# Routed experts: weights kept whole in SBUF, or fetched block by block by a register's address

### What does this kernel compute?

```python
def _L1_ffn_ref(hidden, router_w, expert_bias, gate_w, up_w, down_w, shared_gate_w, shared_up_w, shared_down_w):
    flat = hidden.reshape(-1, Dd)                      # 896 x 256
    logits = flat @ router_w.T                         # E = 32
    scores = jnp.sqrt(jax.nn.softplus(logits))
    _, idx = jax.lax.top_k(scores + expert_bias, K)    # K = 4
    topv = jnp.take_along_axis(scores, idx, axis=1)
    topv = topv / (topv.sum(axis=-1, keepdims=True) + 1e-20)
    probs = jnp.zeros((T, E), flat.dtype).at[jnp.arange(T)[:, None], idx].set(topv)

    def body(acc, xs):
        wg, wu, wd, p = xs
        return (acc + p[:, None] * _clamped_swiglu(flat, wg, wu, wd), None)
    out, _ = jax.lax.scan(body, jnp.zeros_like(flat), (gate_w, up_w, down_w, probs.T))
    return out + _clamped_swiglu(flat, shared_gate_w, shared_up_w, shared_down_w)
...
    x = x + jnp.tanh(g_ffn[1]) * _L1_ffn_ref(_layernorm(x, axis=-1), ...)
```

### Which lines change?

The router's four small tables move into the object that close_heads loads from, ahead of the shared expert's weights, with a semaphore in common; the load of the 32 routed experts is gone. In mix_experts there are six buffers for one expert's weights each. SP reads a block's expert number into a register and loads the weights by DMA from an address made from it, once the block six before has left its last product; TensorE waits for that load and has fixed addresses. The whose table, before 32 operations on GpSimd that compare and multiply, is compared on VectorE in 4 operations, in turn with the here table, and multiplied on GpSimd in 4. The final gathers have a buffer of their own.

```diff
@@ -1703,34 +1703,34 @@
 class ExpertWeights:
-    PARTS = 4
-    def __init__(self, sc, weights_in):
-        self.weights_in = weights_in
+    def __init__(self, sc, weights_in, router_wT, expert_bias, ident_in, plan_in):
+        self.weights_in, self.small_in = weights_in, (router_wT, expert_bias, ident_in, plan_in)
+        self.ident = sc.sb("ident", [128, 128])
+        self.plan = sc.sb("plan", [128, sum(PLAN.values())])
+        self.router = sc.sb("router", [128, CH, E])
+        self.bias = sc.sb("bias", [TT, E])
+        self.small_loaded = sc.sem("small_ld")
         self.shared = sc.sb("shared", [128, WCOLS])
-        self.routed = sc.sb("routed", [128, E * WCOLS])
-        self.shared_loaded, self.loaded = sc.sem("sh_ld"), sc.sem("ld")
+        self.shared_loaded = sc.sem("sh_ld")
     def load(self, sp):
+        router_wT, expert_bias, ident_in, plan_in = self.small_in
+        sp.dma_start(self.ident[:, :], ident_in).then_inc(self.small_loaded, 16)
+        sp.dma_start(self.router[:, :, :], router_wT.rearrange("(c p) e -> p c e", p=128)).then_inc(self.small_loaded, 16)
+        sp.dma_start(self.bias[:, :], expert_bias.partition_broadcast(TT)).then_inc(self.small_loaded, 16)
+        sp.dma_start(self.plan[:, :], plan_in).then_inc(self.small_loaded, 16)
         sp.dma_start(self.shared[:, :], self.weights_in[0]).then_inc(self.shared_loaded, 16)
-        n = E // self.PARTS
-        for k in range(self.PARTS):
-            sp.dma_start(self.routed[:, k * n * WCOLS:(k + 1) * n * WCOLS].rearrange("p (e w) -> p e w", w=WCOLS),
-                         self.weights_in[1 + k * n:1 + (k + 1) * n].rearrange("e p w -> p e w")).then_inc(self.loaded, 16)
-def mix_experts(nc, router_wT, expert_bias, ident_in, plan_in, xs, gate, xn_d, y_d, ew, out):
-    NX, NY, LAG = 8, 4, 4
+def mix_experts(nc, xs, gate, xn_d, y_d, ew, out):
+    NX, NY, NW, LAG = 8, 4, 6, 4
     with ExitStack() as ctx:
         sc = Scope(nc, ctx, "mx")
-        ident = sc.sb("ident", [128, 128])
-        plan = sc.sb("plan", [128, sum(PLAN.values())])
-        wr = sc.sb("wr", [128, CH, E])
-        eb = sc.sb("eb", [TT, E])
+        ident, plan, wr, eb = ew.ident, ew.plan, ew.router, ew.bias
         xn = sc.sb("xn", [TT, NTILE, D])
         xnT = sc.sb("xnT", [128, CH, NT])
         z, e, s2, p, pw, score, choice, keep, tie, cnt, cnt2 = (
...
@@ -1762,10 +1762,11 @@
-        yg = ew.routed[0:TT, 0:NPICK * D].rearrange("p (n k d) -> p n k d", n=NTILE, k=TOPK)
+        w = [sc.sb(f"w{k}", [128, WCOLS]) for k in range(NW)]
+        yg = sc.sb("yg", [TT, NTILE, TOPK, D])
@@ -1787,11 +1789,23 @@

         @block.sync
         def _(sp):
-            sp.dma_start(ident[:, :], ident_in).then_inc(loaded, 16)
-            sp.dma_start(wr[:, :, :], router_wT.rearrange("(c p) e -> p c e", p=128)).then_inc(loaded, 16)
-            sp.dma_start(eb[:, :], expert_bias.partition_broadcast(TT)).then_inc(b_loaded, 16)
-            sp.dma_start(plan[:, :], plan_in).then_inc(plan_loaded, 16)
+            def load_weights(b):
+                wait(sp, y_made, NTILE + b - NW + 1)
+                sp.dma_start(w[b % NW][:, :], ew.weights_in[bass.ds(experts[b], 1)].rearrange("e p w -> p (e w)")
+                             ).then_inc(w_loaded[b % NW], 16)
+
+            def expert(b):
+                return sp.value_load(expert_at[0:1, b:b + 1], min_val=1, max_val=E)
+
+            sp.wait_ge(ended, 2)
+            experts = []
+            for b in range(NW):
+                experts.append(expert(b))
+                load_weights(b)
             for b in range(NBLK):
+                if b + NW < NBLK:
+                    experts.append(expert(b + NW))
+                    load_weights(b + NW)
                 sp.wait_ge(y_kept, b + 1)
                 sp.dma_start(y_d[b * SLOT:(b + 1) * SLOT, :], y[b % NY][:, :]).then_inc(y_stored[b % NY], 16)
             for t in range(NTILE):
@@ -1821,12 +1835,10 @@
             for t in range(NTILE):
                 shared_clip(t)
                 shared_product(t)
-            pool.wait_ge(picked, 1)
-            tokens = plan[0:TT, plan_columns("token")]
+            tokens = plan[0:TT, plan_columns("token")].rearrange("p (n a) -> p n a", a=1).broadcast_to([TT, NTILE, NBLK])
             for k in range(TOPK):
-                for t in range(NTILE):
-                    pool.tensor_scalar(whose[:, k, t, :], plan[0:TT, plan_columns("block")], picks[2][:, t, k:k + 1],
-                                       tokens[:, t:t + 1], ALU.is_equal, ALU.mult).then_inc(whose_made, 1)
+                pool.wait_ge(here_made, 2 * k + 1)
+                pool.tensor_tensor(whose[:, k], whose[:, k], tokens, ALU.mult).then_inc(whose_made, 1)
             pool.wait_ge(x_stored, 16)
             pool.wait_ge(rows_kept, 1)
             for b in range(NBLK):
@@ -1844,7 +1856,7 @@

         @block.tensor
         def _(pe):
-            pe.wait_ge(loaded, 32)
+            pe.wait_ge(ew.small_loaded, 64)
             turn_tokens(pe, None, xn, xnT, t_ps, ident, xn_ready, turned, turn_kept, turn_kept)
             pe.wait_ge(turn_kept, 2 * CH)
             for t in range(NTILE):
@@ -1896,9 +1908,10 @@
             pe.matmul(small_ps[0:E, 4:5], experts_to16[:, :], size16[:, 0:1], start=True, stop=True).then_inc(placed, 1)
             pe.wait_ge(ended, 1)
             pe.matmul(small_ps[0:1, 64:64 + NBLK], ones16[0:E, 0:1], ended16[:, :], start=True, stop=True).then_inc(at_made, 1)
+            pe.wait_ge(ended, 2)
             for k in range(TOPK):
-                pe.wait_ge(here_made, k + 1)
-                pe.wait_ge(whose_made, NTILE * (k + 1))
+                pe.wait_ge(here_made, 2 * k + 2)
+                pe.wait_ge(whose_made, k + 1)
                 for t in range(NTILE):
                     mm = pe.matmul(row_ps[:, 0:NBLK], here[:, k, t, :], whose[:, k, t, :], start=k == t == 0,
                                    stop=k == TOPK - 1 and t == NTILE - 1)
@@ -1913,12 +1926,13 @@
                     mm = pe.transpose(t_ps[b % 2][:, c * SLOT:(c + 1) * SLOT], xg[b % NX][:, c * 128:(c + 1) * 128], ident[:, :])
                 mm.then_inc(x_turned, 1)

-            def gate_up(b, first):
+            def gate_up(b):
+                pe.wait_ge(w_loaded[b % NW], 16 * (b // NW + 1))
                 pe.wait_ge(x_kept, b + 1)
                 wait(pe, clipped, b - 1)
                 for c in range(CH):
                     mm = pe.matmul(gu_ps[b % 2][:, 0:HIDE], xT[b % 2][:, c * SLOT:(c + 1) * SLOT],
-                                   ew.routed[:, bass.ds(first + c * HIDE, HIDE)], start=(c == 0), stop=(c == CH - 1))
+                                   w[b % NW][:, c * HIDE:(c + 1) * HIDE], start=(c == 0), stop=(c == CH - 1))
                 mm.then_inc(gu_made, 1)

             def turn_products(b):
@@ -1926,28 +1940,22 @@
                 wait(pe, h_kept, b - 1)
                 pe.transpose(h_ps[b % 2][:, 0:SLOT], h[b % 2][:, :], ident[:, :]).then_inc(h_turned, 1)

-            def down(b, first):
+            def down(b):
                 pe.wait_ge(h_kept, b + 1)
                 wait(pe, y_kept, b - 1)
-                pe.matmul(y_ps[b % 2][:, 0:D], hT[b % 2][:, :], ew.routed[:, bass.ds(first + DOWN, D)], start=True, stop=True
+                pe.matmul(y_ps[b % 2][:, 0:D], hT[b % 2][:, :], w[b % NW][:, DOWN:WCOLS], start=True, stop=True
                           ).then_inc(y_made, 1)

-            pe.wait_ge(ended, 2)
-            pe.wait_ge(ew.loaded, 16 * ew.PARTS)
             pe.wait_ge(sh_kept, 2 * NTILE)
-            firsts = []
             for s in range(NBLK + LAG):
-                if s < NBLK and s % 8 == 0:
-                    firsts += [pe.value_load(expert_at[0:1, b:b + 1], min_val=0, max_val=(E - 1) * WCOLS)
-                               for b in range(s, min(NBLK, s + 8))]
                 if s < NBLK:
                     turn_rows(s)
                 if 1 <= s <= NBLK:
-                    gate_up(s - 1, firsts[s - 1])
+                    gate_up(s - 1)
                 if 3 <= s < NBLK + 3:
                     turn_products(s - 3)
                 if s >= 4:
-                    down(s - 4, firsts[s - 4])
+                    down(s - 4)

         @block.scalar
         def _(act):
@@ -2089,13 +2097,16 @@
             ch.link(dve.tensor_scalar(at, block_of, float(SLOT), None, ALU.mult))
             dve.tensor_tensor(slot, slot, at, ALU.subtract).then_inc(picked, 1)
             dve.wait_ge(picked, 1)
+            dve.wait_ge(at_made, 1)
+            dve.tensor_scalar(expert_at[:, :], small_ps[0:1, 64:64 + NBLK], float(E - 1), 1.0, ALU.min, ALU.add
+                              ).then_inc(ended, 1)
+            blocks = plan[0:TT, plan_columns("block")].rearrange("p (a b) -> p a b", a=1).broadcast_to([TT, NTILE, NBLK])
+            places = plan[0:TT, plan_columns("place")].rearrange("p (a s) -> p a s", a=1).broadcast_to([TT, NTILE, SLOT])
             for k in range(TOPK):
```

(25 more changed lines are left out.)

### Where does the old version spend its time?

How to read it: one execution, slowest core, us unless ns; L and a number is a source line. 1 busy time by engine, 2 the same in 40 slices (tenths; PEclk the granted TensorE clock), 3 DMA queues, 4 the chain that set the end, 5 groups by cost and what they waited for, 6 DMA issues and landing times. The chain is left out here.

```text
span 1968.5 us, 35276 instructions
## 1 busy us (share of the span) xinstructions
PE 1639.1 (83%) x12254; PEld 1321.0 (67%) x12254; DVE 1235.8 (63%) x3484; ACT 976.0 (50%) x1718; POOL 905.6 (46%) x813
## 2 busy tenths in 40 slices
PE   6899999999999988783479999999999986457780
PEld 5688888888888878772236666676677665346660
DVE  3387888888888844636136767677767774454333
ACT  3455555555555532411137777777777763113340
POOL 2374565456644400001357656775677530165326
PEclk9999999999999998896569999999999998667885
DMA  4623332332233134001001000010001002603333
GB/s 152 194 61 104 79 72 63 98 82 73 63 93 87 28 106 173 1 16 41 16 16 33 17 17 17 17 33 17 17 17 33 2 2 59 260 3 109 110 91 98
DMA packets 90054, 126.54 MB, mean 64 GB/s; under 512 B 11203, under 2 KB 71267, under 8 KB 89414
## 3 DMA queue, kind: packets, MB, share of 16 engines
q1 hardware_dynamic: 80038, 105.18, 18.0%
q0 software_dynamic: 4368, 11.41, 2.4%
q10 hardware_dynamic: 5520, 8.26, 1.2%
HBM read 99.60 MB, written 25.22 MB: 63 GB/s over the span
## 5 line engine op out<-in xcount | busy, mean ns | idle before, releaser
L533 ACT CAST a_pT_hi<-a_t 125x512 fp32r<-125x512 f32 x336 | 175.3, 595 | 276.8 <-PE a_t L482 276.8
L1557 DVE TENSOR_SCALAR_CACHE_REDUCE a_probs<-a_s 112x500 f32<-112x500 f32 (+1 forms) x384 | 246.1, 664 | 38.2 <-PE a_s L1389 37.8
L1412 PEld LDWEIGHTS a_t<-a_ident,a_probs 112*125 112x125 f32 x1536 | 204.7, 188 | 80.4 <-issue 52.3
L581 DVE CUSTOM_DVE_ANT_0 a_probs<-a_s,cx_mask_add 128x500 f32<-128x500 f32 x336 | 216.6, 673 | 50.0 <-issue 49.9
L1412 PE MATMUL a_t<-a_ident,a_probs 112*125 112x112 f32 x1536 | 240.3, 283 | 8.0 <-ACT a_pT L1489 5.6
L594 DVE TENSOR_TENSOR a_pT_lo<-a_t,a_pT_hi 125x512 fp32r<-125x512 f32 x336 | 210.8, 682 | 11.1 <-ACT a_pT_hi L533 10.8
L1585 DVE COPY a_pT<-a_t 125x448 f32<-125x448 f32 x192 | 119.6, 623 | 150.1 <-PE a_t L1412 149.9
L1497 ACT ACTIVATE a_probs<-a_probs,a_row_min 112x1484 f32<-112x1484 f32 x128 | 197.4, 1542 | 16.7 <-DVE a_row_min L1580 16.7
L555 ACT ACTIVATE a_probs<-a_probs,a_row_min 128x1500 f32<-128x1500 f32 x112 | 175.6, 1568 | 18.7 <-DVE a_row_min L586 18.7
L482 PEld LDWEIGHTS a_t<-a_ident,a_probs 128*125 128x125 f32 x1344 | 163.4, 187 | 12.0 <-ACT a_probs L555 3.8
L42 POOL TENSOR_TENSOR cx_cT_hi<-cx_rawT,cx_ones 128x1500 fp32r<-128x1500 f32 x16 | 43.0, 2689 | 277.5 <-DMA cx_raw<-in_ctx 277.5
(11 more groups left out here) (368 smaller groups left out, 3851.5 us busy)
## 6 DMA issues: line engine op xcount, KB each, us to landing
ew_routed<-in_expert_w SPq DMA_DIRECT2D x4, 3072.0 KB, 25.1
cx_rawT<-in_ctxT SPq DMA_DIRECT2D x16, 750.0 KB
cx_raw<-in_ctx SPq DMA_DIRECT2D x16, 750.0 KB
a_rawT<-in_ctxT SPq DMA_DIRECT2D x16, 750.0 KB, 4.2
y_d<-mx_y SPq DMA_DIRECT2D x59, 128.0 KB, 1.7
cx_q_raw<-q_d SPq DMA_DIRECT2D x16, 448.0 KB, 14.3
c_raw<-o_d SPq DMA_DIRECT2D x4, 1792.0 KB, 9.0
qT<-inv_d SPq DMA_DIRECT2D x16, 256.0 KB, 4.3
```

What stands on the lines that cost most here:

```text
L533: act.copy(pT_hi[unit][:, 4 * f:4 * f + 4, r * RT:(r + 1) * RT], t_ps[f][0:KT, :].rearrange("p (k t) -> p k t", t=RT)).then_inc(turn_hi, 1)
L581: ins = dve.tensor_tensor_reduce(probs[s % 2][:, keys], s_ps[c][:, 0:CK], cx.mask_add[p][:, keys], -SCALE, BIG, ALU.add, ALU.min, part_min ...
L1412: mm = pe.transpose(bank[0:KT, r * TT:(r + 1) * TT], probs[u % 2][:, r, TILE[j] * KT:(TILE[j] + 1) * KT], ident[0:TT, 0:TT])
L1557: dve.tensor_scalar(probs[p][:, r, first + lo:first + CK], s_ps[0:TT, r, lo:CK], -SCALE, BIG, ALU.mult, ALU.min, accum_out=part_min[:, p, ...
```

### What were the times without the change?

| what | us |
|---|---|
| median of 3 runs | 1967.46 |
| the profiled execution, its own time | 1970.67 |
| its span in the trace | 1968.5 |
| TensorE busy | 1639.1 (83%) |
| VectorE, ScalarE, GpSimd busy | 1235.8, 976.0, 905.6 |
| close_heads' projection on TensorE begins | 1668.09 |
| mix_experts begins on SP's queue | 1684.63 |
| TensorE begins the router's transposes (L806) | 1703.80 |
| the block loop begins and ends on TensorE | 1774.12 to 1918.7 |
| place table on VectorE (L2093), 4 operations | 1.23 each |

### Did it help?

Change in run time: -1.2%.

The changed kernel takes 1944.3 us, the median of 4 runs (1942.18 to 1949.76), against 1968.32 us for the kernel before in the same job: a ratio of 0.9877, 95% interval 0.9849 to 0.9905. That is 24 us less, where 45 us were forecast.

What follows compares the result with a forecast made beforehand. Only the last 300 us could move, with the layer norm, TensorE's table shares and the loop's DMA work as new limits. Savings of 14 us (router), 10 (token table) and 21 (loop) made 45: 1922 us, range 1896 to 1950.

Steps and rivals of the forecast that it cites:

- the three terms: In the last 300 us, from close_heads on: savings of 14 us in the router, 10 in the token table, 21 in the loop.
- The router, forecast 14 us: Start of mix_experts: small tables issued ahead of the weights save 11 us, plus 3 us for a less crowded start.
- the 11 us forecast for that term: Router: with small tables already there, VectorE's layer norm ends last, at about 1692 instead of TensorE's release at 1703.80.
- 3 us more for a start no longer crowded: Router: a further 3 us saved because the 12.6 MB of routed weights no longer crowd the start.
- The token table, forecast 10 us: Token table: replacing GpSimd's 32 small operations, 21.79 us of the chain, brings rows 8 to 12 us earlier, counted as 10.
- GpSimd works beside VectorE: Token table: VectorE needs about 2 us per choice while GpSimd works at the same time.
- the forecast's other limit: Token table: TensorE's four shares of 3.65 us, 14.6 us in all, become the limit unless its clock rises.
- The loop, forecast 21 us: Block loop: without register-read stops of 4.39 us a round, it falls from 145 to 124 us.
- the new limit is DMA, 2.0 us a block, with jitter 2.1: Block loop: 0.96 us of existing DMA work plus 1.03 us of weights per block sets the pace, 124 us in all.
- The rival that the forecast named: Block loop: loads landing after 8.7 us make 2.9 us steps, 171 us, kernel near 1970 us; slower given 0.05.
- the bad case: Block loop: landing time over three steps of buffer lead sets the pace, making the loop 26 us longer.
- the likely case: Block loop: DMA work sets the pace at 2.1 us a block with jitter, 124 us, a gain of 21 us.

### Why was the prediction right in direction and too high in gain?

The kernel became 24 us faster, inside the forecast range of 1896 to 1950 us but 22 us short of the forecast 1922 us. The main cause of the measured gain is the router's earlier start: its transposes begin 24.5 us after close_heads' first DMA, where they began 42.4 us after it, 17.9 us less, out of 22.7 us that the changed part as a whole gained in the two profiles. The main cause of the shortfall is the loop over the blocks, which gained 3.7 us where 21 us were counted. Two of the three terms came out at less than half, so that the time lies in the range is owed to the range's width.

- **The router, forecast 14 us, measured 17.9 us.** The forecast said that the layer norm would end last once the small tables were loaded first, and it does: TensorE's wait at the transposes is now for VectorE's normalised tokens (8.55 us) and no longer for a DMA (26.0 us). With the experts' weights put back into SBUF behind the small tables, 11.8 us of the gain stayed, close to the 11 us forecast for that term. The term that was mis-sized is the "3 us more for a start no longer crowded": it measured 6.1 us, and not by crowding on the DMA engines: VectorE ended its work ahead of the layer norm 17.3 us after close_heads' first DMA in both kernels. SP needed 20.39 us to issue the four loads of 3072 KB each, and close_heads could not end before SP was done; VectorE idled 5.92 us for it, and 0.32 us afterwards.
- **Part of it is lost again behind the transposes.** The router's product took 6.18 us instead of 3.54 us, because TensorE ran it at a granted clock of 0.50 and not 0.92. The forecast had no such term; why the clock rose later is open.
- **The token table, forecast 10 us, measured 3.7 us** (from the last of the picks to the row list, 21.9 us against 25.6 us). The step that failed is "GpSimd works beside VectorE". GpSimd's first product took 6.98 us, while the later ones took 0.97 us, and it ended only 0.8 us after the last of VectorE's eight comparisons; so TensorE began its 13.89 us of products at 1732.10 us, 7.8 us after VectorE's first comparison. When VectorE waited for each product before it went on, every product took 0.97 us and the stage was 4.5 us shorter: with the 3.7 us that makes 8.2 us, within the 8 to 12 us forecast. The Trainium skill's page SBUF — State Buffer states, under "Who interferes with whom", that a VectorE instruction with two SBUF inputs contends with a GpSimd instruction that reads SBUF. The comparisons read two tables in SBUF and the trace agrees: 6.98 us beside them, 0.97 us without them. Of the forecast's other limit, four products of 3.65 us at the low clock, 14.6 us were said and 13.89 us measured.
- **The loop, forecast 21 us, measured 3.7 us.** The stops for the register reads, 26.6 us of TensorE's waits, did go, and the clock in the loop rose from 0.84 to 0.96, as forecast. The step that failed is "the new limit is DMA, 2.0 us a block, with jitter 2.1": it took the work of the DMA engines for the pace and forgot how far ahead a load can be asked for. A buffer comes free three steps before its next use. In most rounds of the trace's chain a load starts about 1.5 us after the block's output copy begins, and it lands 5.0 us later in the median; 6.5 us over three steps is an estimate of 2.2 us a block, TensorE's own products in between not counted. The loop took 140.4 / 59 = 2.38 us a block, with 30.6 us of TensorE's waits for weights in it. With ten buffers these waits are gone, the loop takes 116.0 us and the kernel 1920.8 us. There the DMA engines are indeed full (0.98 of the 90 us from 1755 us on), and a block takes 116.0 / 59 = 1.97 us, close to the 2.0 us forecast; that the kernel's time meets the forecast 1922 us as well is luck, as the loop then gains 28 us for the 21 us forecast and the token table still 3.7 us for 10 us. With half the bytes of each load, and still six buffers, a load landed in 3.9 us, the loop took 122.3 us, and TensorE still waited 15.3 us.
- **The rival that the forecast named, a loop slower than before, had the right mechanism at the wrong size.** It said that a load which lands after 8.7 us makes a step of 2.9 us, a third of it. The median was 5.0 us, and TensorE's clock did not fall but rose from 0.84 to 0.96, so the loop came out just shorter than before instead of 26 us longer. The forecast used this rule for the bad case alone; with 5.0 us to land and 1.5 us to be issued it already sets the pace of the likely case.

In sum, streaming the weights is worth about 9 us here (1953.5 us with resident weights, 1944.3 us without), and 6.1 us of that lie ahead of the loop, in what SP no longer has to issue.

### What carries over to other kernels?

When resident data are turned into loads by block, work out two paces and take the slower: the bytes over the DMA rate, and the time from asking to landing, with the issue behind it, over the number of steps by which a buffer is free ahead of its use; more buffers mend only the second, and here that was worth some 23 us (ten buffers against six). A long DMA issue on a queue can hold the end of a stage although nobody waits for its data. Two engines that hold each other up, as VectorE and GpSimd did here, may be faster in turns than side by side: look for one operation of a group that takes several times its fellows' time.

### What did the runs show of the hardware that was not expected?

- The router's product of 32 matmuls took 3.54 us at a granted clock of 0.92 in the kernel before, where TensorE had been idle for 26.0 us and then done 3.45 us of transposes. It took 6.18 us at 0.50 after the change, with 8.55 us of idleness and the same transposes ahead of it, and 6.2 us in the runs with resident weights and with ten buffers (14.5 and 8.1 us idle). So the longest idleness was followed by the earliest rise; why is open.
- TensorE stayed at the low level of 1.2 GHz, a granted clock of 0.50, through 13.89 us of table products without a pause; in the block loop the clock was 0.57 in the first 3.8 us and 1.00 in the 3.8 us behind them.
- Loads of 384 KB reached the rate of large ones in single slices only. With ten buffers, and with gathers and stores beside the loads, the DMA engines were busy 0.98 of the stretch from 1755 to 1845 us; they moved 384 to 405 GB/s in 12 of its 40 slices and 321 GB/s on average, as against 381 GB/s in the 24 us of the kernel before in which they had loads of 3072 KB. The Trainium skill's page DMA: Bandwidth & Descriptors asks, under "Rules for kernel authors", for at least 1 MiB in each DMA for the highest bandwidth. The averages agree with it, but the gathers and stores are in them, so no run here shows what the size of a load alone does.
- A busy share near one does not fix the rate: 0.98 went with 321 GB/s there, 0.99 with 381 GB/s in the kernel before. In the loop of the kernel after, the share was 0.83 at 253 GB/s, so the engines were not full; with ten buffers they moved more than that in 29 of the 40 slices.
